# A graph network of two layers on one core: seven more chunks of gathered rows go to SyncE in layer 0

### What is the reference?

```python
h = jnp.maximum(_layernorm(x), 0.0)
feat_all = jnp.einsum('ni,rhid->rnhd', h, conv_weights)      # 8 relations, 4 heads of 64
feat_src_e = feat_all[edge_type, src]                        # the rows gathered, 256 numbers per edge
el = jnp.sum(feat_src_e * attn_l[edge_type], axis=-1)
er = jnp.sum(feat_all[edge_type, dst] * attn_r[edge_type], axis=-1)
e = leaky_relu(el + er, 0.2)
m = segment_max(e, dst)
ex = jnp.exp(e - m[dst])
alpha = ex / segment_sum(ex, dst)[dst]
x = x + segment_sum(alpha[..., None] * feat_src_e, dst) + h_bias
```

### What does the change do?

SyncE now also brings the first chunk (0) of groups 4, 8, ... 28; groups 6, 10, ... 30 stay as they were. Each of these 14 chunks is issued in pieces of 32, 64 and 32 rows, where the 7 chunks before were issued in pieces of 48, 48 and 32. GpSimd leaves the seven new chunks out, and its wait at the start of such a group moves to chunk 1. The count of DMAs that `attend` waits for follows from `direct0`.

```diff
         def direct0(g):
 
-            return 31 if g > 3 and g % 4 == 2 else None
+            return (0, None, 31, None)[g % 4] if g > 3 else None
...
-                    for ahead, first, last in ((3, 0, 48), (2, 48, 96), (1, 96, 128)):
+                    for ahead, first, last in ((3, 0, 32), (2, 32, 96), (1, 96, 128)):
                         if g + ahead < NG and direct0(g + ahead) is not None:
                             row_loads0(sp, SYE, g + ahead, first, last)
...
                     if layer == 0 and g >= 2 and k != direct0(g):
                         past = max(0, base0(g) + k - base0(g - 2))
-                        if past in (8, 16, 24, 28) or k == 0:
+                        if past in (8, 16, 24, 28) or k == (direct0(g) == 0):
                             pool.wait_ge(s_pair, ...)
```

### What did one profiled run look like?

The page is one execution under the profiler, slowest core; times in us unless marked ns, Lnnn a source line. Parts: engine busy times, 40 slices in busy tenths (PEclk is TensorE's granted clock), DMA queues, the critical chain, the costliest instruction groups (busy, mean ns, idle before and its releaser), DMA issues.

```text
span 2907.0 us, 38487 instructions
## 1 busy us (share of the span) xinstructions
PE 1817.6 (63%) x8319; PEld 1460.6 (50%) x8319; DVE 1604.4 (55%) x3360; ACT 588.7 (20%) x1181; POOL 2006.0 (69%) x2113
## 2 busy tenths in 40 slices
PE   7993556665556655566669956565566665655554
PEld 6983445444445444445458844444444444444443
DVE  6775667766677667677677732333333332333335
ACT  4633222222222222222115510000000000000004
POOL 5856777777777777777740057777777777777774
PEclk9995777777777777777789977878877777778877
DMA  8566455554555554555435543333333333333433
GB/s 224 212 232 182 129 147 145 147 145 133 140 146 146 145 144 130 145 145 147 127 114 190 185 137 110 109 110 109 110 109 110 109 109 109 109 110 109 110 106 96
DMA packets 181003, 397.57 MB, mean 137 GB/s; under 512 B 52106, under 2 KB 104386, under 8 KB 172448
## 3 DMA queue, kind: packets, MB, share of 16 engines
q0 software_dynamic: 93152, 255.66, 32.6%
q1 hardware_dynamic: 83264, 137.20, 13.8%
q10 hardware_dynamic: 4352, 2.24, 0.4%
HBM read 320.39 MB, written 74.55 MB: 136 GB/s over the span
## 4 chain that ended last, share of the span: by engine, by line
POOL 51%; PE 23%; issue 18%; DVE 4%; DMA 3%; ACT 1%; DVEq 0%; POOLq 0%; ACTq 0%; SPq 0%
POOL ZX L880 51%; PE PB L1934 11%; PE PB L1877 10%; DMA ZX<-tab,KI 3%; PE PB L1986 0%; DVE OHZ L1576 0%; PE PB L2037 0%; PE PB L1868 0%; DVE ACC L1359 0%; ACT OHZ L1729 0%; DVE EV L1403 0%; DVE ZX L1387 0%; ACT ACC L1835 0%; PE PB L1869 0%; DVE st L949 0%
## 5 line engine op out<-in xcount | busy, mean ns | idle before, releaser
L880 POOL DMA_INDIRECT ZX<-tab,KI x1918 | 1829.2, 954 | 792.8 <-issue 574.2
L1934 PE MATMUL PB<-ZX,OHZ 128*128 128x260 f32 (+1 forms) x3850 | 1174.4, 466 | 453.0 <-DMA ZX<-tab,KI 297.9
L1934 PEld LDWEIGHTS PB<-ZX,OHZ 128*128 128x128 f32 x3850 | 888.4, 238 | 667.1 <-DMA ZX<-tab,KI 306.4
L1359 DVE TENSOR_TENSOR ACC<-ACC,PB 128x260 f32 (+1 forms) x997 | 421.5, 423 | 840.6 <-PE PB L1934 825.0
L1877 PE MATMUL PB<-wh,hx 128*128 128x512 f32 (+2 forms) x980 | 306.1, 384 | 7.9 <-DVE hx L981 7.6
L1387 DVE TENSOR_TENSOR ZX<-ZX,PB 128x2048 f32<-128x2048 f32 (+1 forms) x125 | 283.9, 2272 | 0.0
L1813 ACT ACTIVATE hxl<-ERM 128x256 fp32r<-128x256 f32 x30 | 12.5, 416 | 1127.1 <-DVE ERM L1594 1127.1
L2037 PE MATMUL PB<-IDX,E 128*128 128x128 f32 (+1 forms) x32 | 15.1, 472 | 330.7 <-DVE E L1406 330.7
L2002 PE MATMUL PB<-pick,ERM 128*128 128x16 f32 (+1 forms) x504 | 111.7, 371 | 170.2 <-DVE ERM L1368 170.2
L1877 PEld LDWEIGHTS PB<-wh,hx 128*128 128x128 f32 x980 | 188.3, 192 | 30.3 <-ACT hx L1684 8.2
L2002 PEld LDWEIGHTS PB<-pick,ERM 128*128 128x128 f32 (+1 forms) x504 | 108.3, 326 | 183.3 <-DVE ERM L1368 183.3
(11 more groups left out here) (336 smaller groups left out, 1611.8 us busy)
## 6 DMA issues: line engine op xcount, KB each, us to landing
qs<-tab SPq DMA_DIRECT2D x2688, 1.0 KB
tab<-ZX SPq DMA_DIRECT2D x34, 1024.0 KB, 4.7
qa<-tab ACTq DMA_DIRECT2D x2176, 1.0 KB
OHZ<-dlt SPq DMA_DIRECT2D x31, 1024.0 KB
ZX<-tab,KI POOLq DMA_INDIRECT x1918
tab<-ZX SPq DMA_DIRECT2D x24, 1040.0 KB, 4.3
ZX<-tab SPq DMA_DIRECT2D x896, 1.0 KB
TD<-typ SPq DMA_DIRECT2D x31, 256.0 KB
```

Of the source, the lines that this page charges most:

```text
L880: pool.indirect_dma_start(to, None, tab, at).then_inc(d_fe[g % 2][part(g, k) * layer], 16)
L1359: dv.tensor_tensor(a, a, bank(done + i)[:, 0:width], ALU.add).wait_op(*previous, "sem-ge").then_inc(*o.of(s_add))
L1934: last = pe.matmul(p, OH[:, slot, k + i, :], rows_, start=(i == 0), stop=(i == n - 1))
```

### How fast was the old version?

| | before |
|---|---|
| median of three runs | 2906.04 us (2902.11 to 2906.84) |
| the profiled execution: its own time, its span | 2908.83 us, 2907.0 us |
| PE, DVE busy | 1817.6 us (63%), 1604.4 us (55%) |
| ACT, POOL busy | 588.7 us (20%), 2006.0 us (69%) |
| indirect DMAs issued by POOL at L880, both layers | 1918 |
| DMAs of one row issued by SP at L507, layer 0 | 896 |

### What did the forecast say?

GpSimd's gathers set layer 0's pace, but SyncE's late rows were expected to delay attend and cost GpSimd about 2.9 us seven times, 20 us in all: 2925 us, 2898 to 2935 in 8 cases of 10.

### Faster or slower?

Run time stayed within half a per cent, up by 0.32%.

| | before | after |
|---|---|---|
| median | 2906.47 us (2902.11 to 2908.16, 10 runs) | 2915.11 us (2911.77 to 2918.07, 10 runs) |
| ratio to before, 95% interval | | 1.0032 (1.0023 to 1.0042) |
| span of the profiled execution | 2907.0 us | 2915.0 us |

The change costs 8.6 us. GpSimd issues seven gathers less, as the earlier trace rows set against the page after shows, but its idle time grew. The lines are from the costliest groups and the DMA issues of the page after; the first is the answer to the earlier trace rows.

A forecast was written before the change was run, and what follows sets the result against it.

The forecast's parts named there:

- Seven gathers less are worth 7 x 1.25 = 8.8 us if nothing else comes last: Layer 0, GpSimd: seven chunks of 1.25 us each leave it, 8.8 us less if nothing else comes last.
- SyncE comes last in one turn of four: Turn before a group that is a multiple of four: SyncE's rows are expected last; the other turns have room.
- Attend comes 45.1 us after the one before: 17.35 us to the first row, 24.8 us for 64 rows and about 1 us for one more reading of keys, 2 us to land: SyncE's turn from attend at 992.47: last rows land near 1037.6, so attend starts about 5 us later than now.
- 2.1 us of the delay are slack, about 2.9 us are lost in each cycle: GpSimd at chunk 8 of the next group: 2.1 us slack, about 2.9 us lost in place of 1.25 us won.
- Seven times 2.9 is 20 us: Whole kernel: about 2.9 us lost seven times, 20 us in all, for a predicted 2925 us.
- The way to the other side, rows that leave soon enough: In that turn rows land before 1031.2: all 8.8 us won, 2897 us; chance of faster by over 0.2% 0.13.

### Why was the prediction right, and where a size was off?

The forecast was 2925 us, slower by 19; measured were 2915.1, slower by 8.6. Some words first. A chunk is 128 edges, a group 32 chunks. GpSimd gathers a chunk every 1.25 us, so 31 chunks take 38.8 us. `attend` is the first step of VectorE for a group and needs all rows of the group. A turn is what SyncE does for one group; the change puts pieces of two chunks into the turns before groups 4, 8, ... 28.

The main cause of the measured 8.6 us: in such a turn SyncE serves the group three ahead first, and that piece must wait until TensorE has used a pair of chunks that still lies in its place. The last 32 rows of the next group, which attend needs, stand behind that wait and behind 32 rows that nobody needs yet. Attend starts 42.4 to 43.9 us after the last one, 42.9 in the mean, and GpSimd's own gathers would have let it start about 4 us earlier. Attend late means TensorE's pairs late, and GpSimd, which sets the pace of layer 0, stalled 3.1 us in the mean (2.7 to 3.9) at chunk 8 of the next group, seven times. With the order in the turn reversed and all else the same the kernel took 2894.7 us, 10.0 less than the kernel before beside it (2904.7); with 16 more rows in front it took 2961.1, 56.4 more. The new sizes of the pieces alone (2905.9 us) and the new chunks alone (2904.5 us) cost nothing that can be told from none.

The wait holds SyncE for about 4.1 us of such a turn: from the start of the last load to the first row it is 6.3 us in the mean, and 2.2 with the order reversed. That is as much as attend is late, so by this estimate the 32 rows in front would have done next to no harm without the wait. No run takes the two apart.

- **Seven gathers less are worth 7 x 1.25 = 8.8 us if nothing else comes last.** Right. With the nearest group served first this shows: 10.0 us by the medians (the interval allows 7 to 14), and a cycle of four groups of 158.2 us in place of 159.4, which is 8 us over seven. Where the other 2 us of the medians come from isn't shown; the profiled execution of that kernel was the slowest of its six, with a span 7.7 us shorter than before.
- **SyncE comes last in one turn of four.** Right. Ten waits of attend ended with SyncE's rows; seven belong to groups 4, 8, ... 28. The other three, at 475.87, 796.82 and 1119.47 us, cost little or nothing: they came 38.9, 39.0 and 39.8 us after the attend before them, and the last of these times holds a stall of GpSimd of 0.8 us, at 1087.6 us.
- **Attend comes 45.1 us after the one before: 17.35 us to the first row, 24.8 us for 64 rows and about 1 us for one more reading of keys, 2 us to land.** The path was right and each term too large, 2.2 us together. The reading of keys (1.28 us for 16 rows) was already inside the 0.388 us for each row, so it was counted twice: 64 rows took 25.1 us in all, not 25.8. The first row left 16.3 us after attend in the mean of the seven turns (15.9 to 17.5); the turn that the forecast was read from is the longest. From the end of the last row DMA to attend it was 1.5 us (1.3 to 1.7); the 2 us came from no row.
- **2.1 us of the delay are slack, about 2.9 us are lost in each cycle.** The mechanism held, chunk 8 of the next group is where GpSimd stood, but the slack was too large. The loss was (1481.65 - 1470.35 + 0.33) / 7 = 1.7 us in each cycle, by the last attends of the two traces and the 0.33 us by which the stage began earlier. Against the 40.0 us of before attend was 2.9 us late, not 5.1, so only 1.2 us were slack. The run of 12 matmuls whose end frees GpSimd's room explains most of that: 3.06 us in the row that the forecast used, 3.7 us in the mean of the seven turns (2.96 to 4.25). Two of them, from the chain of waits of the kernel after:

```profile
561.87 3.73 PE PB L1934 x12
...
1205.95 4.25 PE PB L1934 x12
```

So an attend forecast 2.2 us too late and a slack forecast about 1 us too large in part made up for each other, which is luck.

- **Seven times 2.9 is 20 us.** The attention stage became 11.6 us longer, and the whole kernel 8.6. In the two profiled executions 3.3 us are won back behind the last attend: some 0.8 us up to the first product of layer 1, 1.3 us in these products and 1.2 us behind them. Those are single executions, and no cause of these small terms is shown.
- **The way to the other side, rows that leave soon enough.** It didn't happen with this order, and it is what the reversed order brings about.

The Trainium skill, in "DMA: Bandwidth & Descriptors" (Anatomy of one DMA), says that "any semaphore wait happens on the issuing sequencer before dispatch". The trace agrees: rows for one group, whose room was long free, left only after SyncE's wait for another group's room ended at 1013.6 us.

The same section of the Trainium skill gives about 2.0 us as the fixed cost of a DMA on GpSimd's path. No run here isolates that cost: the gather in the chain took 2.96 us with its data. The single row, issued by SyncE, was there after 1.58 us, and that measured figure is the one to use here.

### What carries over to other kernels?

In an in-order queue that feeds several deadlines, issue what is due next first, and let the pieces that are far ahead, above all those that wait for room, come last; here that order alone decides between a gain of 10 us and a loss of 8.6. Time more than one turn before pricing a chain: the turn read here was the longest of seven in one term and the shortest in another. Before work is moved to an engine that "has time", compare not its busy share but the moment at which its last piece lands with the moment at which the consumer could start. A late start cost the pacing engine here its delay less the slack at the first buffer that it waits for, so look for that buffer in the timeline.

### What did the runs show of the hardware?

- Reading 16 row addresses from SBUF into registers on SyncE took 1.28 us in the median (1.20 to 1.57, 112 readings of the kernel after), and each row DMA 0.23 us, about 0.32 us from one to the next. So a row costs 0.39 us of the queue, and a chunk of 128 some 50 us of SyncE, against 1.25 us of GpSimd for one indirect DMA of the same 128 rows.
- A second row stream of 896 DMAs beside GpSimd's gathers did not slow them: 952 ns for one after, 955 with the reversed order, 954 before.
- The 0.30 us behind each gather stayed as it was in every kernel (0.305 us in the mean of layer 0, in each of the six).
